# Attention and a mixture of experts on one core: upper results loaded by quarters of the tokens, residual added from PSUM

## The edit

The table stage also works out, for each quarter of the tokens (four sequences), how many tiles must have been stored until all upper results of the quarters ahead are there: the tiles ahead of the last expert, and those of the last expert that hold tokens of these quarters. For this, `slotb` keeps the positions of all 16 sequences. SyncE waits for the first count, loads the lower half, and then loads two upper pieces behind each further count; the last two pieces wait for all 39 tiles as before. ScalarE copies the residual, piece by piece, to four PSUM banks (the first four copies between the last tiles). VectorE adds the lower and then the upper piece to it, in sixteen operations of 512 columns instead of four of 1024 and eight of 512.

```diff
@@ sync
-            counts = load_registers(sp, low_count[:], 16 * RA * -(-TILES // EU), 16 * RA)
-            least = [sp.alloc_register(f"low_count{m}") for m in range(EU)]
-            for count, positive in zip(counts, least):
-                sp.reg_alu(positive, count, 16 * RA, ALU.max)
-            sp.wait_ge(tab, TAB_STEPS)
-            for done, count in zip(st_y, least):
-                sp.wait_ge(done, count)
+            least = [sp.alloc_register(f"due_count{m}") for m in range(EU)]
+            sp.wait_ge(due_ok, 7)
+
+            def wait_due(g):
+                counts = load_registers(sp, due_count[:, g, :], 16 * RA * -(-TILES // EU), 16 * RA)
+                for count, positive in zip(counts, least):
+                    sp.reg_alu(positive, count, 16 * RA, ALU.max)
+                sp.wait_ge(due_ok, 7)
+                for done, count in zip(st_y, least):
+                    sp.wait_ge(done, count)
+
+            wait_due(0)
             for g in range(LOWS):
                 load_results(0, slice(IN_LOW * g, IN_LOW * (g + 1)), ld_low[g])
-
-            for m in range(EU):
-                sp.wait_ge(st_y[m], 16 * RA * len(range(m, TILES, EU)))
-            for g in range(HIGHS):
-                load_results(1, slice(IN_HIGH * g, IN_HIGH * (g + 1)), ld_high[g])
+            for n in range(GROUPS):
+                if n < GROUPS - 1:
+                    wait_due(n + 1)
+                else:
+                    for m in range(EU):
+                        sp.wait_ge(st_y[m], 16 * RA * len(range(m, TILES, EU)))
+                for g in range(n * HIGHS // GROUPS, (n + 1) * HIGHS // GROUPS):
+                    load_results(1, slice(IN_HIGH * g, IN_HIGH * (g + 1)), ld_high[g])
@@ vector, table stage: three operations go, seven come, behind the tables that the tiles need
-            nc.vector.tensor_tensor(before_last[:], tiles_b[0:1, :], ends[0:1, E - 2:E - 1].to_broadcast([1, TABLE]),
-                                    ALU.is_lt).then_inc(tab, 1)
...
+            due = B // GROUPS
+            nc.vector.tensor_scalar(ahead_rows[:], slotb[0:1, due:B:due, 0, E - 1], float(TR - 1 - (E - 1) * REGION), None,
+                                    ALU.add).then_inc(due_ok, 1)
+            dve.wait_ge(due_ok, 1)
+            nc.vector.tensor_scalar(ahead_tiles[:], ahead_rows[:], TR.bit_length() - 1, None,
+                                    ALU.logical_shift_right).then_inc(due_ok, 1)
+            nc.vector.tensor_copy(until[:, 0:1], ends[0:1, E - 2:E - 1]).then_inc(due_ok, 1)
+            dve.wait_ge(due_ok, 2)
+            nc.vector.tensor_tensor(until[:, 1:GROUPS], ahead_tiles[:], ends[0:1, E - 2:E - 1].to_broadcast([1, GROUPS - 1]),
+                                    ALU.add).then_inc(due_ok, 1)
...
@@ vector, the sums
-            for g in range(LOWS):
-                tiles = slice(IN_LOW * g, IN_LOW * (g + 1))
-                dve.wait_ge(ld_low[g], 16)
-                nc.vector.tensor_tensor(osum[:, tiles], x1_sb[:, tiles], yb[:, 0, tiles], ALU.add).then_inc(low_ok, 1)
-            for g in range(HIGHS):
-                tiles = slice(IN_HIGH * g, IN_HIGH * (g + 1))
+            def piece(t, g):
+                return t[:, IN_HIGH * g:IN_HIGH * (g + 1)].rearrange("p t c -> p (t c)")
+
+            def add_low(g):
+                dve.wait_ge(ld_low[g * IN_HIGH // IN_LOW], 16)
+                dve.wait_ge(part_ok, g + 1)
+                nc.vector.tensor_tensor(ps_part[g % 4], ps_part[g % 4], piece(yb[:, 0], g), ALU.add).then_inc(low_ok, 1)
+
+            def add_high(g):
                 dve.wait_ge(ld_high[g], 16)
-                dve.wait_ge(low_ok, LOWS)
-                nc.vector.tensor_tensor(osum[:, tiles], osum[:, tiles], yb[:, 1, tiles], ALU.add).then_inc(out_ok, 1)
+                dve.wait_ge(low_ok, g + 1)
+                nc.vector.tensor_tensor(piece(osum, g), ps_part[g % 4], piece(yb[:, 1], g), ALU.add).then_inc(out_ok, 1)
+
+            for g in range(4):
+                add_low(g)
+            for g in range(0, HIGHS, 2):
+                add_high(g)
+                add_high(g + 1)
+                if g + 4 < HIGHS:
+                    add_low(g + 4)
+                    add_low(g + 5)
@@ scalar
+            def part(g):
+
+                if g >= 4:
+                    act.wait_ge(out_ok, g - 3)
+                nc.scalar.copy(ps_part[g % 4], x1_sb[:, IN_HIGH * g:IN_HIGH * (g + 1)].rearrange("p t c -> p (t c)")
+                               ).then_inc(part_ok, 1)
+
             def estep(i, c, expert):
                 if has(i, c, TILES):
                     gelu(i, c, expert[c])
                 if has(i, c - 2, TILES):
                     weigh(i, c - 2)
+                if isinstance(i, int) and c in (TILES - 2, TILES - 1, TILES, TILES + 1):
+                    part(c - TILES + 2)
...
                 act.dma_start(ov[:, tiles, :], osum[:, tiles]).then_inc(st_out, 16)
+                if g + 4 < HIGHS:
+                    part(g + 4)
```

More of the change, by code:

```diff
@@ L80, in block_kernel @@
         LOWS, HIGHS = B * NT // IN_LOW, B * NT // IN_HIGH
+        GROUPS = 4
         x_sb = sb("x_sb", [P, B * NT, C], F32)
@@ L138, in block_kernel @@
         seen = sb("seen", [P, 2, NT, E], BF16)
-        slotb = sb("slotb", [P, 2, NT, E], F32)
+        slotb = sb("slotb", [P, B, NT, E], F32)
         slotp = sb("slotp", [P, 2, NT, TOPK, E], F32)
@@ L158, in block_kernel @@
         tile_row = sb("tile_row", [1, TABLE], I32)
-        before_last = sb("before_last", [1, TABLE], F32)
-        low_tiles = sb("low_tiles", [1, EXPERT_UNROLL], F32)
-        low_count = sb("low_count", [1, EXPERT_UNROLL], I32)
+        ahead_rows = sb("ahead_rows", [1, GROUPS - 1], I32)
+        ahead_tiles = sb("ahead_tiles", [1, GROUPS - 1], I32)
+        until = sb("until", [1, GROUPS], F32)
+        before_due = sb("before_due", [1, GROUPS, -(-TILES // EXPERT_UNROLL) * EXPERT_UNROLL], F32)
+        due_tiles = sb("due_tiles", [1, GROUPS, EXPERT_UNROLL], F32)
+        due_count = sb("due_count", [1, GROUPS, EXPERT_UNROLL], I32)
         head_experts = sb("head_experts", [1, 8], I32)
@@ L196, in block_kernel @@
         ps_crow = bank[6][:, C:2 * C]
+        ps_part = [bank[n][:, :] for n in (0, 1, 4, 5)]
         ps_h = [[bank[2 + 2 * n + k // 2][:, k % 2 * TR:(k % 2 + 1) * TR] for k in range(HC)] for n in range(2)]
@@ L303, in block_kernel @@
         out_ok = sem("out_ok")
+        due_ok = sem("due_ok")
+        part_ok = sem("part_ok")
         st_out = sem("st_out")
@@ L364, in block_kernel @@
         WEIGHT_STEPS = {2: range(0, 1), 3: range(1, 2), 4: range(2, 3), B: range(3, 6), B + 1: range(6, 8)}
-        TAB_STEPS = 23
+        TAB_STEPS = 20
         block = ctx.enter_context(nc.Block())
@@ L858, in slot_by_expert @@
                 dve.wait_ge(pos_mm, q + 1)
-                nc.vector.tensor_tensor(slotb[:, par].rearrange("p a e -> p (a e)"), ps_pos,
+                nc.vector.tensor_tensor(slotb[:, bass.ds(q, 1)].rearrange("p o a e -> p (o a e)"), ps_pos,
                                         cf_sb[:, CF_BASE:CF_BASE + NT * E], ALU.add).then_inc(slotb_ok, 1)
@@ L865, in slot_picked @@
                 nc.vector.tensor_tensor(slotp[:, par], onehot[:, par],
-                                        slotb[:, par].unsqueeze(2).to_broadcast([P, NT, TOPK, E]),
+                                        slotb[:, bass.ds(q, 1)].rearrange("p o a e -> p (o a) e").unsqueeze(2).to_broadcast([P, NT, TOPK, E]),
                                         ALU.mult).then_inc(slotp_ok, 1)
@@ L1007, in _ @@
             nc.vector.tensor_copy(tail_rows[:], tile_row[:, EU + span:EU + span + 8]).then_inc(tab, 1)
+            due = B // GROUPS
[8 more added lines that the diff above has]
+                                    ALU.add).then_inc(due_ok, 1)
+            dve.wait_ge(due_ok, 4)
+            all_turns = -(-TILES // EU) * EU
+            nc.vector.tensor_tensor(before_due[:], tiles_b[0:1, 0:all_turns].unsqueeze(1).to_broadcast([1, GROUPS, all_turns]),
+                                    until[:].unsqueeze(2).to_broadcast([1, GROUPS, all_turns]), ALU.is_lt).then_inc(due_ok, 1)
+            dve.wait_ge(due_ok, 5)
+            nc.vector.tensor_reduce(due_tiles[:], before_due[:].rearrange("p g (n u) -> p g u n", u=EU),
+                                    AX.X, ALU.add).then_inc(due_ok, 1)
+            dve.wait_ge(due_ok, 6)
+            nc.vector.tensor_scalar(due_count[:], due_tiles[:], float(16 * RA), None, ALU.mult).then_inc(due_ok, 1)
             for n in range(sum(map(len, WEIGHT_STEPS.values())), 2 * E):
```

## What the kernel has to compute

```python
# x: 16 x 256 x 128, float32; 8 experts, 2 for each token, hidden width 512
x = x + attention(layernorm(x))          # rotary embedding, causal softmax, output projection
x_flat = layernorm(x).reshape(-1, 128)
w, ind = jax.lax.top_k(x_flat @ Wr, 2)
w = jax.nn.softmax(w, axis=-1)
combine = einsum('tke,tk->te', one_hot(ind, 8), w)
for e in range(8):                       # dense in the reference
    h = gelu(x_flat @ W1[e] + b1[e])
    acc = acc + combine[:, e, None] * (h @ W2[e] + b2[e])
x = x + acc
```

## Baseline

| | |
|---|---|
| median of 3 runs | 296.22 us (294.39 to 296.62) |
| the profiled execution: time, span | 293.97 us, 292.0 us |
| mean granted clock of TensorE, share of full speed | 0.911 |
| TensorE matmul busy | 213.9 us, 73% |
| VectorE busy | 229.2 us, 78% |
| ScalarE busy | 165.7 us, 57% |
| GpSimd busy | 174.8 us, 60% |

### Profiler output for the unedited kernel

The page is one execution under the profiler, slowest core; times in us unless marked ns, Lnnn a source line. Parts: engine busy times, 40 slices in busy tenths (PEclk is TensorE's granted clock), DMA queues, the critical chain, the costliest instruction groups (busy, mean ns, idle before and its releaser), DMA issues.

```text
span 292.0 us, 8265 instructions
## 1 busy us (share of the span) xinstructions
PE 213.9 (73%) x2113; PEld 187.5 (64%) x2114; DVE 229.2 (78%) x983; ACT 165.7 (57%) x481; POOL 174.8 (60%) x169
## 2 busy tenths in 40 slices
PE   0778875888888888653028999999999999995000
PEld 0557764677777677542026989898998989994000
DVE  4338999999999999977936879788787878889052
ACT  3225764666666666655407777776777777863000
POOL 6001165776776677787500777777777778777500
PEclk9999999999999999955558999999999999999555
DMA  7999001111111111111723564444334343272199
GB/s 219 290 350 294 9 20 39 40 37 37 47 37 37 46 40 43 44 48 47 192 45 57 86 110 102 105 99 109 86 94 97 89 94 86 62 264 108 47 290 282
DMA packets 49829, 30.87 MB, mean 106 GB/s; under 512 B 35369, under 2 KB 42930, under 8 KB 49810
## 3 DMA queue, kind: packets, MB, share of 16 engines
q1 hardware_dynamic: 40608, 18.94, 25.9%
q0 software_dynamic: 4544, 9.48, 10.0%
q10 hardware_dynamic: 4658, 2.23, 2.6%
HBM read 11.90 MB, written 13.61 MB: 87 GB/s over the span
## 4 chain that ended last, share of the span: by engine, by line
issue 29%; DVE 28%; POOL 16%; PE 10%; DMA 10%; ACT 3%; POOLq 1%; SPq 1%; DVEq 1%; ACTq 0%
POOL ybuf L1292 13%; DVE st L650 4%; DVE rope_a L711 4%; DMA ybuf<-ys,dest 3%; DVE rope_b L711 3%; DMA slots<-rows,slot 2%; DVE nmax L726 2%; DMA wf<-ybuf 2%; POOL slots L1261 2%; DVE x_sb L741 2%; DVE rows L751 1%; DVE topi L782 1%; DVE qkT L720 1%; POOL rstd L1248 1%; PE bank L612 1%
## 5 line engine op out<-in xcount | busy, mean ns | idle before, releaser
L1292 POOL DMA_INDIRECT ybuf<-ys,dest x78 | 88.4, 1133 | 42.5 <-issue 23.9
L1204 ACT ACTIVATE hid<-bank,b1c 128x256 f32<-128x256 f32 x156 | 61.2, 475 | 39.9 <-PE bank L614 39.2
L1261 POOL DMA_INDIRECT slots<-rows,slot x64 | 64.3, 1005 | 25.1 <-issue 20.1
L632 PE MATMUL bank<-whl,hhl 128*128 x312 | 57.9, 220 | 0.0
L633 PE MATMUL bank<-whl,hhl 128*128 x312 | 57.6, 219 | 0.0
L631 PE MATMUL bank<-whl,hhl 128*128 x312 | 57.5, 220 | 0.0
L612 PE MATMUL bank<-xtT,whl 128*128 128x256 f16 x156 | 43.3, 278 | 14.5 <-DMA xtT<-slots 13.0
L1038 DVE SCALAR_TENSOR_TENSOR hhl<-hid,hhl 128x1024 f16<-128x1024 f32 x39 | 47.8, 1226 | 1.3
L613 PE MATMUL bank<-xtT,whl 128*128 128x256 f16 x156 | 43.3, 277 | 0.0
L614 PE MATMUL bank<-xtT,whl 128*128 128x256 f16 x156 | 43.3, 277 | 0.0
L1036 DVE TENSOR_SCALAR hhl<-hid 128x1024 f16<-128x1024 f32 x39 | 27.1, 696 | 19.8 <-ACT hid L1204 19.1
(11 more groups left out here) (139 smaller groups left out, 475.3 us busy)
## 6 DMA issues: line engine op xcount, KB each, us to landing
wf<-w SPq DMA_DIRECT2D x1, 2048.0 KB, 9.6
wf<-ybuf SPq DMA_DIRECT2D x4, 512.0 KB, 6.0
wf<-ybuf SPq DMA_DIRECT2D x8, 256.0 KB, 5.4
out<-x_sb ACTq DMA_DIRECT2D x8, 256.0 KB, 4.7
ybuf<-ys,dest POOLq DMA_INDIRECT x78
slots<-padt SPq DMA_DIRECT2D x8, 133.0 KB, 3.7
slots<-rows,slot POOLq DMA_INDIRECT x64
slots<-padt SPq DMA_DIRECT2D x1, 931.0 KB, 6.0
```

Of the source, the lines that this page charges most:

```text
L632: nc.tensor.matmul(ps, hh, lo, start=False, stop=False)
L1204: op = nc.scalar.activation(hid[:, c % 2, k, :], ps_h[c % 2][k], ACT.Gelu, bias=b1c[:, bass.ds(e, 1), k], scale=1.0 / (XS * WS))
L1261: nc.gpsimd.indirect_dma_start(slots, bass.IndirectOffsetOnAxis(slot[:, par, a, k:k + 1], 0), rows[:, par, a, :], None).then_inc(scat[par] ...
L1292: nc.gpsimd.indirect_dma_start(ybuf, bass.IndirectOffsetOnAxis(dest[:, c % EU, a:a + 1], 0), ys[:, c % 3, a, :], None).then_inc(st_y[c % E ...
```

## Expected

The prediction took the last 36 us as what the change acts on, with upper loads waiting for the last scatter's landing. A 7.3 us shorter tail less a 2.3 us later landing nets 5.0: 296.2 becomes 291.2 us, range 288.0 to 294.6.

## On the chip

Run time went down by 3.1%.

The changed kernel takes 286.43 us (285.69 to 289.29, 4 runs) against 296.42 us (294.39 to 296.96, 4 runs) beside it: ratio 0.9693, 95% interval 0.9612 to 0.9774. Forecast were 291.2 us, 288.0 to 294.6. The profiled executions have spans of 292.0 and 284.7 us.

What follows compares the result with a forecast made beforehand.

Steps and rivals of the forecast that it cites:

- the direction: Whole kernel: faster by over 1% with chance 0.80, within 1% 0.14, slower by over 1% 0.06.
- the main term: From the first upper load's issue to the end: 8.3 us instead of 15.65, so 7.3 us less.
- The tail of two loads, two sums, two stores: Work left behind the last scatter's landing: 2.67, 0.87 and 0.69 us plus 4.1 for the last store, together 8.3 us.
- The loss under the last scatters: Loads, stores and sums moved under the last scatters delay the last landing 2.3 us, about half a microsecond per last four issues.
- forecast gain of 5.0 us: Whole kernel: net gain after the time given back at the last scatters, so 296.2 becomes 291.2 us.
- The scatter of 1.97 us: On GpSimd: a scatter issued while VectorE summed took 1.97 us against 0.96, a sign of time given back.
- the lower sums as such: On VectorE ahead of the first upper sum: they cost nothing, as VectorE has 8.8 us of idle time there.
- the 6.63 us of one landing: Scatter landing during the lower loads: its 6.63 us was a sign that six moved loads and stores give time back.
- The small operations: The table's seven small operations, like ScalarE's four copies, fill idle time.
- The strongest way to the slower side: Last six scatters each slowed 1 us, last landing 6.63 us instead of 2.24: 10.4 lost against 7.3 gained, 299.3 us.

Runs made afterwards that it cites:

- first comparison: The changed kernel beside the kernel before, four runs each: 286.43 against 296.42 us, ratio 0.9693.
- second comparison: The unaltered changed kernel run again beside the kernel before and the variant with sums from SBUF, on one chip: 286.89 against 294.03 us, ratio 0.9729.

## Looking back

### Why the prediction was wrong: the direction and the main term held, the loss did not come

**The main cause.** The kernel became faster because only two of eight upper loads still lie behind the landing of the last scatter. With the quarters taken back out of the changed kernel, and nothing else, it took 292.33 us against 294.31 of the kernel before (ratio 0.9938), with 15.54 us from the first upper load to the end; with the quarters it is 8.71 us in one trace and 8.04 us in another, and 286.89 against 294.03 us (ratio 0.9729). Each pair was run on one chip. By the difference of the two ratios the quarters are worth about 6 of the 7 us.

**The tail of two loads, two sums, two stores: the number held, in part by luck.** Forecast were 8.3 us instead of 15.65, built from single steps of the trace before; measured 8.71 and 8.04. The gain of 7.3 us was put right within half a microsecond of 6.94. Its parts were off in ways that cancel: in the trace with 8.71 us the first load reached its sum 3.92 us after its issue (275.99 to 279.91) and not 2.67, the second sum came 1.37 us behind the first and not 0.87, and the last sum began 3.42 us before the end, where 0.69 for the sum and 4.1 for the store had been set. The count held for the loads alone. In the same trace, behind the landing at 275.88 six sums began (two lower, four upper) and not two, and five stores were issued and not two, for VectorE waited for ScalarE's copies to PSUM and started one pair of upper sums about every 3.1 us (271.60, 274.67, 277.76). This did not set the end, as the last two loads came later still: VectorE waited 0.88 us for the first of them.

**The loss under the last scatters: the step that failed.** The prediction let the last landing, and with it the first of the waiting loads, come 2.3 us later: half a microsecond for each of the last four scatters and a little on the landing. The load was issued 0.36 us earlier (275.99 against 276.35). In a second trace of the changed kernel it was issued at 277.76, but there the expert stage's first scatter had already started 2.3 us later than before the change; from the eighth scatter from the last to this load's issue both traces are shorter than the 14.13 us before, with 13.32 and 13.15 us. In the first trace the forecast was off by 2.66 us here; less the 0.4 us by which the tail was longer than forecast, that is the distance from the forecast gain of 5.0 us to the 7.3 us by which the spans differ. Two things were misread:

1. The scatter of 1.97 us beside VectorE's sum was read as the price of any sum that meets a scatter, and the lower sums as such were held to cost nothing, since VectorE is idle for 8.8 us behind them. But that price was being paid in the kernel before and belongs to sums with both inputs in SBUF. The kernel before without its lower sums took 292.18 us against 294.31 (ratio 0.9925) and started its last six scatters within 6.33 us instead of 7.78; with sums from PSUM, in the two traces of the changed kernel, they took 6.32 and 6.33 us; with sums from SBUF in the changed kernel 6.84 and 7.60. So the change brought 1.46 us here where a loss was set. The Trainium skill, in "SBUF — State Buffer", section "Who interferes with whom", says that a VectorE instruction with two SBUF inputs contends with a GpSimd instruction that reads SBUF, and one with at most one SBUF input (outside the two-port modes) does not, and that the order of issue decides who waits. The traces agree on the operands: of the last six scatters, those begun in the middle of an SBUF sum took 1.09 to 1.97 us, those begun during a PSUM sum or 0.23 us ahead of an SBUF sum 0.95 and 0.96 us. The same section tells of a probe in which such a sum did not stall a transfer; here sums of this kind held up the issue of scatters, and the measurement decides. The prediction gave the operand in PSUM no value.
2. The late landings cost no more than before. The prediction took the 6.63 us of one landing under the lower loads as a sign of what six more loads and six stores would do. In the first trace of the changed kernel ScalarE waited 3.5 us for scatters to land (2.3 before), yet GpSimd did not wait on ScalarE at all; in the second ScalarE waited 1.2 us and GpSimd 1.4 us (1.0 before). The last landing took 3.36 us in the first and 2.34 in the second, against 2.24, so it gave back 0.1 to 1.1 us. The Trainium skill's "DMA: Bandwidth & Descriptors", section "Anatomy of one DMA — SWDGE (gpsimd) path", puts the fixed part of such a transfer at about 2.0 us, most of it the receipt of the write; the 2.24 and 2.25 us of landings with little else in flight agree with the size, and no run here shows the parts.

**The small operations: no cost to be seen.** The seven operations of the table were to fill idle time. GpSimd's wait ahead of the expert stage's first scatter is 17.3 us in the kernel before and 16.9 and 17.6 us in the changed one.

**The size in the runs.** The first comparison gave 10.0 us, the second 7.1 us, the traces 7.3 us. About 2 us of the first is that the kernel before took 296.42 us there and 294.03 to 294.31 us elsewhere; why is not shown, but single runs spread as far: in the second comparison eleven runs of the kernel before went from 292.59 to 296.72 us, and the three above 295.9 us were those with the lowest granted clock (0.886 to 0.891). Even without this the changed kernel, at 286.4 and 286.9 us, lies below the predicted 288.0 to 294.6.

**The strongest way to the slower side: it did not come.** It needed every one of the last scatters slowed by 1 us and a last landing of 6.63 us. In the changed kernel none of the last six took over 0.96 us and the last landed in at most 3.36 us.

**What stays open.** With the first six stores left out, the stretch from the last scatter's start to the end was 9.63 us in one trace, against 12.18 and 10.49 us with them; the median of 285.33 us (ratio 0.9721) is not apart from the full kernel's 0.9729. How much of the 1.1 us on one last landing is due to stores issued beside it (272.31 and 272.91 us, the scatter at 272.52) is argued from this, not shown.

### What to carry to other kernels

When results are gathered behind the last of many stores, ask which of them were complete long before, and load those early: here this took six of eight loads and three or four of eight output stores off the end, worth 6.9 us of 15.65. A sum of single steps from the old trace sized it within half a microsecond, though its steps were off by more and cancelled. Before charging a long instruction as the price of new overlap, look whether the old kernel already pays it, and whether the change alters what causes it. Where GpSimd's issue of transfers is on the path, take one input of VectorE's concurrent sums from PSUM, or make these sums short: with the quarters in place PSUM saved 0.5 to 1.3 us of issue time in the traces, and 0.45 us in the medians, which the intervals do not set apart.

### What the runs showed of the hardware

- GpSimd's issue of an indirect scatter took 0.96 us with VectorE idle or at work with one input in PSUM, and 1.09 to 1.97 us when it began in the middle of a sum of two SBUF inputs. Scatters that began 0.23 us ahead of such a sum kept 0.95 and 0.96 us, and these sums kept their 0.69 us.
- The added time followed what was left of the sum under way, less 0.12 to 0.14 us, in all seven such scatters: 0.26 us left gave 0.13 us more, 0.52 us gave 0.40, 1.14 us (a sum of 1,024 columns) gave 1.01, and 0.07 us gave nothing. So a scatter waited for one sum and not for the sums behind it; beside sums of 512 columns it took at most 1.36 us.
- The sums were not the only such work. A scatter that began while VectorE split the hidden layer, with both inputs in SBUF, took 1.55 us, with 0.71 us of the operation left (kernel before, timelines of 255 to 292 and 226 to 292):

```profile
261.71 1.22 DVE L1038 SCALAR_TENSOR_TENSOR hhl<-hid,hhl 128x1024 f16<-128x1024 f32 x1
```

```profile
262.22 1.55 POOL L1292 DMA_INDIRECT ybuf<-ys,dest  x1 [0.30 <-issue]
```

- A VectorE sum of 512 float32 columns took 0.69 to 0.70 us with both inputs in SBUF or one in PSUM, so moving the operand cost VectorE no busy time; it cost ScalarE eight copies of 0.6 us, and VectorE waits for them.
- An indirect scatter landed in 2.25 us with little else in flight and in 6.63 us (before the change) to 7.63 us (quarters undone) while the four lower loads of 512 KB were in flight.
